# Reordering the ramp of a gated attention and feed-forward kernel: statistics, low parts and residuals of the first batches

**Profile.** One profiled execution on the slowest core, in us unless ns is written; L12 is line 12 of the kernel. 1 busy time (PEld: TensorE's weight loads), 2 busy tenths in 40 slices (PEclk: granted clock), 3 DMA queues, 4 the chain that ended last, 5 costly groups with the idle time before them and its releaser, 6 DMA issues.

```text
span 372.1 us, 6247 instructions
## 1 busy us (share of the span) xinstructions
PE 363.9 (98%) x2146; PEld 344.6 (93%) x2146; DVE 240.9 (65%) x722; ACT 170.2 (46%) x283; POOL 177.3 (48%) x114
## 2 busy tenths in 40 slices
PE   8999899899999999999999999999999999999996
PEld 8676889798998999999999989999999999999996
DVE  1378989799588357875579476793578745553401
ACT  1456986505644566425735258244664251044030
POOL 0017998148714943288414845078241880032510
PEclk9999999899999999999999999999999999999999
DMA  7999913314704290315603173131913110001102
GB/s 253 375 385 385 389 58 113 114 57 151 245 26 147 84 291 22 114 56 160 234 0 123 46 262 133 56 113 56 276 63 112 57 59 0 2 0 56 58 0 113
DMA packets 20866, 48.80 MB, mean 131 GB/s; under 512 B 2160, under 2 KB 6384, under 8 KB 20848
## 3 DMA queue, kind: packets, MB, share of 16 engines
q1 hardware_dynamic: 20528, 48.54, 37.1%
q10 hardware_dynamic: 320, 0.03, 0.1%
HBM read 40.18 MB, written 8.39 MB: 131 GB/s over the span
## 4 chain that ended last, share of the span: by engine, by line
PE 83%; DVE 8%; issue 3%; POOL 2%; ACT 1%; DMA 1%; POOLq 0%; DVEq 0%
PE bank L1182 57%; PE bank L1192 9%; PE bank L1298 5%; PE bank L1268 4%; PE bank L1229 2%; PE bank L1212 2%; DVE x L934 2%; DVE resid L840 1%; DVE x_stats L940 1%; DMA x_w<-in_x 1%; POOL cd_lo L480 1%; PE bank L1353 1%; PE bank L1238 1%; PE bank L1222 0%; DVE x_w L830 0%
## 5 line engine op out<-in xcount | busy, mean ns | idle before, releaser
L1182 PE MATMUL bank<-w_ext_hi,xt_hi 128*128 128x384 f32 (+1 forms) x384 | 132.6, 345 | 0.0
L1182 PE MATMUL bank<-w_ext_lo,xt_hi 128*128 128x384 f32 (+1 forms) x384 | 129.8, 338 | 0.0
L1182 PE MATMUL bank<-w_ext_hi,xt_lo 128*128 128x384 f32 (+1 forms) x384 | 129.7, 338 | 0.0
L1182 PEld LDWEIGHTS bank<-w_ext_hi,xt_hi 128*128 128x128 f32 x384 | 72.8, 190 | 0.8 <-ACT s_scaled L608 0.3
L1182 PEld LDWEIGHTS bank<-w_ext_hi,xt_lo 128*128 128x128 f32 x384 | 72.6, 189 | 0.3
L1182 PEld LDWEIGHTS bank<-w_ext_lo,xt_hi 128*128 128x128 f32 x384 | 72.5, 189 | 0.0
L503 POOL TENSOR_TENSOR fin<-fin,resid 128x1024 f32<-128x1024 f32 x15 | 36.0, 2399 | 28.0 <-ACT fin L652 19.8
L652 ACT ACTIVATE fin<-bank,fin_shift,fin_scale 128x384 f32<-128x384 f32 (+1 forms) x45 | 25.3, 632 | 39.5 <-PE bank L1298 25.4
L480 POOL TENSOR_TENSOR cd_lo<-cd_raw,cd_hi 128x1024 fp32r<-128x1024 f32 x10 | 23.8, 2399 | 28.5 <-ACT cd_hi L596 28.5
L626 ACT ACTIVATE y<-x,x_neg_mean 128x1024 f32<-128x1024 f32 x16 | 18.5, 1154 | 33.5 <-DVE x_var L947 32.8
L497 POOL TENSOR_TENSOR resid<-x,tf_bias 128x1024 f32<-128x1024 f32 x14 | 33.2, 2393 | 0.6
(11 more groups left out here) (140 smaller groups left out, 697.6 us busy)
## 6 DMA issues: line engine op xcount, KB each, us to landing
out<-fin SPq DMA_DIRECT2D x15, 512.0 KB, 2.7
cd_raw<-in_ctx_cols SPq DMA_DIRECT2D x14, 512.0 KB, 7.4
xd_raw<-in_x_cols SPq DMA_DIRECT2D x14, 512.0 KB, 8.2
cs_raw<-in_ctx SPq DMA_DIRECT2D x14, 512.0 KB, 6.0
x_w<-in_x SPq DMA_DIRECT2D x14, 512.0 KB, 3.3
w_ext_raw<-in_w_ext_t SPq DMA_DIRECT2D x4, 768.0 KB, 14.1
w_ext_raw<-in_w_ext_t SPq DMA_DIRECT2D x2, 784.0 KB, 11.6
cd_first<-in_ctx_cols SPq DMA_DIRECT2D x4, 256.0 KB, 4.6
```

The lines of the kernel that those rows point to most:

```text
L1182: last = nc.tensor.matmul(dst, w_at(weights[a], k), m_at(moving[c], k), start=(k == 0 and (a, c) == PARTS[0]), stop=(k == steps - 1 and (a ...
```

**Timings so far.**

| what | before |
|---|---|
| time of the profiled execution | 373.9 us |
| its span in the profile | 372.1 us |
| TensorE busy | 363.9 us, 98% |
| VectorE / ScalarE / GpSimd busy | 65% / 46% / 48% |
| chain that ended last | PE 83%, DVE 8%, issue 3% |
| granted TensorE clock, 40 to 52 us / 52 to 76 us / 76 to 96 us | 1.00 / 0.93 / 1.00 |
| TensorE busy, 20 to 40 us / 52 to 76 us / 130 to 345 us | 18.49 of 20 / 22.37 of 24 / 215.00 of 215 |
| x1 of batch 0 on VectorE, tile 0 / tile 1 | 1.28 / 1.92 us |
| first product of b_up (`rest_up` of batch 0, tile 0) starts | 64.88 us |

**Task.**

```python
# x, ctx: 8 x 256 x 1024 (batch, C, D)
xn = layernorm(x)
t, p, g = Wt @ ctx, Wp @ xn, Wg @ ctx           # per batch, over C
att = sum(p * g) per group of 32 rows           # 8 groups
y = blockdiag(Wz) @ (att * t)
y = (y - mu_group) * rsqrt(var_group + eps) * gn_w + gn_b + ctx
x1 = x + tanh(g_xattn) * y
h = layernorm(x1)
combine = renormalised top-2 of softmax(h @ W_router.T)     # 8 experts
lora = sum over experts of combine * (h @ A.T) @ B.T * 2    # rank 16
out = x1 + tanh(g_ffn) * (h @ W_base.T + b_base + lora)
```

**Change tried.** It alters only the order of work and the waits that go with it; the arithmetic is the same.

- VectorE takes all four y statistics of batch 0 before the scaled gate vector and the weighted sums.
- GpSimd splits two k-slices of the first weight chunk, then waits for the second x1 tile of batch 0 before it goes on; the first half of the second chunk comes after both rstd computations. The low part of b_up is made in two halves.
- ScalarE copies batch 0's second hct high part before `finish(0, 0)`.
- VectorE forms batch 1's first x1 tile and its statistics before the second residual of batch 0, and takes two low parts of batch 1's transposes before the first xd low part of batch 2.
- In the steps from batch 2 on, VectorE's second `hct_low` stands between the statistics of the two tiles of the next x.

```diff
@@ GpSimd
             rstd_group(0)
             pool.wait_ge(x1_ready, 1)
-            half_low(0, 0)
+            half_low(0, 0, 2)
+            pool.wait_ge(x1_ready, T)
+            half_low(0, 0, 2, 2)
             half_low(0, 1)
-            half_low(1, 0, 2)
             rstd_x(1)
-            half_low(1, 0, 2, 2)
             rstd_x1(0)
+            half_low(1, 0)
             half_low(1, 1)
...
             pool.wait_ge(up_hi, 1)
-            nc.gpsimd.tensor_tensor(b_up[1][:, :], b_up_raw[:, :], b_up[0][:, :].bitcast(F32), ALU.subtract)\
-                .then_inc(up_split, 1)
+            for h in range(HALVES):
+                at = slice(h * NF, (h + 1) * NF)
+                nc.gpsimd.tensor_tensor(b_up[1][:, at], b_up_raw[:, at], b_up[0][:, at].bitcast(F32), ALU.subtract)\
+                    .then_inc(up_split, 1)
@@ ScalarE
             x1_center(1, 0)
+            hct_high(0, 1)
             finish(0, 0)
-            hct_high(0, 1)
@@ VectorE, x1_sum
-                        dve.wait_ge(resid_ready, count(T, b, 0))
+                        dve.wait_ge(resid_ready, 1 if is_batch(b, 1) else count(T, b, 0))
+                elif is_batch(b, 1):
+                    dve.wait_ge(resid_ready, T)
@@ VectorE, batch 0
             y_stat(0, 1)
+            y_stat(0, 2)
+            y_stat(0, 3)
             dve.wait_ge(tanh_done, 1)
...
-            y_stat(0, 2)
             dve.wait_ge(wg_loaded, 16)
             att_sum(0, 0)
             att_sum(0, 1)
-            y_stat(0, 3)
             y_means(0)
@@ VectorE, batch 1
             gate(0, 1)
-            residual_early(0, 1)
             group_scalars(1)
             x1_sum(1, 0)
             group_shift(1)
             x1_stat(1, 0)
+            residual_early(0, 1)
             x1_sum(1, 1)
             hct_low(0, 1)
             x1_stat(1, 1)
-            xd_low(2, 0)
             xt_low(1, 0)
             xt_low(1, 1)
+            xd_low(2, 0)
             xd_low(2, 1)
@@ VectorE, ends
                 if prepare:
-                    next_stats(i + 1)
+                    next_stats(i + 1, 0)
                 hct_low(i - 1, 1)
                 if prepare:
+                    next_stats(i + 1, 1)
                     next_inputs(i + 1)
@@ TensorE, rest_up
-                    pe.wait_ge(up_split, 1)
+                    pe.wait_ge(up_split, HALVES)
```

More of the change, by code:

```diff
@@ L1107, in _, with next_stats @@
             y_means(2)
[L1109 to L1112, removed]
+            def next_stats(b, t):
+                x_stat(b, t)
+                x_scalars(b, t)
             def next_inputs(b):
```

**Predicted.** The change could act only in the ramp, since TensorE never waits from about 127 us to the tail. Gains of 1.1 + 0.8 = 1.9 us of 372.7 us gave 370.9 us, range 369.6 to 372.5.

**Effect.** The edit hardly moved the run time (-0.47%).

| what | before | after |
|---|---|---|
| median, 22 runs each | 373.63 us | 371.38 us |
| ratio of after to before | | 0.9953, 95% interval 0.994 to 0.9966 |
| profiled execution, its span | 373.9 us, 372.1 us | 371.44 us, 369.6 us |
| TensorE / VectorE busy | 363.9 / 240.9 us | 361.9 / 241.6 us |

The change makes the kernel faster by 0.47% (0.34 to 0.60%), about 1.75 us of 373.6 us. The ratio is taken over fast runs alone (two of the 22 before, at 380 us, were in a slower state), so it is not the quotient of the medians. The busy time of VectorE did not fall; what fell is waiting.

What follows compares the result with a forecast made beforehand.

Steps and rivals of the forecast that it cites:

- The first term: Ramp, batch 2's cs_lo, read by TensorE at 88.0 us: VectorE's lead of 1.1 us is what passes this point.
- the second: Behind batch 2's cs_lo: hct_lo no longer waits for the second x tile, so TensorE's 0.8 us wait goes whole.
- cs_lo of batch 2 lets only VectorE's lead pass: TensorE could gain more, but meets cs_lo, ending at 87.9 us and read at 88.0 us; only 1.1 us passes.
- VectorE runs about 1.1 us ahead: Batch 1 on VectorE: no 3.37 us residual before x1, no 1.76 us idle; x1 waits about 2 us; lead 1.1 us.
- GpSimd's pause moves its later work by 2 us: GpSimd in the ramp: group rstd from 60.55 to about 62.5 us, b_up's low part ending about 65.5, not 63.6 us.
- About 0.4 us of the first wait survives, then TensorE waits about 1 us for b_up: TensorE's 1.3 us wait for batch 0's transposes' low parts shrinks to 0.4 us; b_up, read at 64.88 us, may cost 1 us.
- The 0.8 us wait behind hct_lo goes whole: TensorE's later wait for the transposed gated product's low part: all 0.8 us goes, as hct_lo no longer waits for x.
- The clock: TensorE after its 1.4 us wait: the granted clock of 0.93 should recover, but that gain meets batch 2's cs_lo.

**Why the prediction came out right, and where its steps failed.**

The main cause of the gain is one moved line on ScalarE: the copy of batch 0's second hct high part ahead of the finish of tile 0. Alone, in the kernel before, it took the time down to a ratio of 0.9951 (0.9926 to 0.9975); the whole change measured 0.9953. VectorE had idled 1.76 us for that copy, ahead of a stretch in which it works without pause until cs_lo of batch 2, and TensorE had waited 1.4 us for the hct_lo made from it. Before the change TensorE and cs_lo reached the same point 0.1 us apart (88.03 and 87.89 us); the moved line brings both forward, and TensorE then waits 0.9 us for cs_lo. The order of x1 and residual on VectorE alone measured 0.9992 (0.9968 to 1.0017), batch 0's part alone (its y statistics, GpSimd's pause and new order, b_up in halves) 0.9999 (0.9974 to 1.0024), and hct_lo between the statistics alone 1.0003 (0.9987 to 1.0019).

- **The time.** Forecast 370.9 us within 369.6 to 372.5; measured 371.38 us. The sum was 1.1 + 0.8 us. The profile shows 1.85 us gained at cs_lo and 2.5 us in all; the timed gain is about 1.75 us. The first term was too small and the second did not hold by itself, and the two errors offset each other, so the close number is in part luck.
- **"cs_lo of batch 2 lets only VectorE's lead pass": right in the profiles.** TensorE was 3.35 us ahead in front of it and 1.85 us behind it. Statistics of 1.3 us added ahead of cs_lo delayed TensorE to 0.1 us after the new end of cs_lo.
- **"VectorE runs about 1.1 us ahead": mis-sized, and credited to the wrong work.** It ended cs_lo 1.81 us earlier. The forecast shared the lead between the new place of the residual and ScalarE's earlier copy. The residual did fall from 3.37 to 1.22 us, but x1, now in its place next to GpSimd's making of b_up's low part, rose from 1.28 to 2.11 us, and to 3.20 us when only the moves of batch 1 on VectorE and ScalarE were made. The collision changed its victim; with ScalarE's line alone the residual still took 3.38 us and nothing was lost.
- **"GpSimd's pause moves its later work by 2 us": failed.** The group rstd started at 60.83 instead of 60.55 us. The forecast let the pause through in full; but the six weight slices that GpSimd does behind the pause took 0.99 us each, where ten in a row had taken 1.18 us each, and the rstd of batch 0's x1 behind them 0.70 instead of 1.68 us. So x1 waited 0.84 us for the group rstd, not 2.
- **"About 0.4 us of the first wait survives, then TensorE waits about 1 us for b_up": half right.** Of the first wait 0.7 us survived. The lead was about 1.2 us at 50 us, since x_rstd came at 40.62 instead of 42.33 us and no longer held TensorE. The wait for b_up was 1.2 us and consumed it all.
- **"The 0.8 us wait behind hct_lo goes whole": failed.** It vanished from the profile, but alone the move gained nothing that could be measured, and in its profile 0.4 us came back as a wait for the second cs_lo of batch 3, where VectorE's sum of ctx and the first x tile had started ahead of GpSimd's small rstd. Besides, the wait is not in every execution: where the second x tile of batch 3 landed after 3.3 to 3.5 us instead of 4.3 to 4.8, as in the profiles with ScalarE's line alone and with VectorE's order for batch 1 alone, it did not arise even with the old order.
- **The clock.** That the lower clock would recover was right in the profile; the forecast gave it no gain behind cs_lo, and the runs of the kernel before show none. The profile before had a granted clock of 0.60 from 72 to 76 us, with products 0.32 instead of 0.17 us apart; with only hct_lo moved between the statistics, the same 1.4 us wait was followed by a clock of 1.00, and TensorE then merely waited 0.9 us in front of the products that read cs_lo. Of the runs of the kernel before that were timed beside the experiments, ten had a mean granted clock of 0.995, like the profiled one, and took 373.4 us in the mean; 26 at 1.00 took 373.5 us. In the kernel after, two at 0.994 and 0.995 took 373.4 and 373.6 us, where 15 at 1.00 took 371.5 us; what lowered the clock there is open.

These are the two stretches behind that wait in the kernel before (length; busy time and count of PE, of its weight loads, of VectorE, ScalarE and GpSimd; then the granted clock, DMA share and GB/s):

```profile
66.00:72.00 6.00, 4.37 (x28) 3.78 (x26) 4.12 (x13) 3.38 (x6) 1.27 (x1) 0.98 0.49 167
72.00:76.00 4.00, 4.00 (x18) 4.00 (x17) 3.92 (x10) 2.33 (x4) 0.00 (x0) 0.60 0.05 16
```

and the same stretches of the kernel after:

```profile
66.00:72.00 6.00, 6.00 (x41) 5.93 (x40) 5.31 (x11) 4.56 (x8) 1.29 (x1) 1.00 0.33 120
72.00:76.00 4.00, 4.00 (x25) 4.00 (x24) 4.00 (x5) 0.91 (x3) 0.00 (x0) 1.00 0.00 0
```

The slices from 66 to 76 us look like the whole story, 43 weight loads before against 64 after, but 1.5 of the 3.35 us of lead were waiting time a few microseconds later.

What stays open is how far the way through cs_lo carries. With batch 0's part alone VectorE still idled 1.77 us before hct_lo, yet it ended cs_lo at 86.09 us in the profile, as early as after the whole change, and the timed runs gained nothing; they scattered from 371.32 to 375.33 us, and why is not known. VectorE's order for batch 1 alone took 1.24 of the 1.76 us of idle time away without a gain that could be measured. Whether that order adds anything behind ScalarE's line is open too (with both, 0.9959, 0.994 to 0.9977): each profile with it has a pause of 0.46 us on VectorE ahead of the first cs_lo of batch 2 that the others do not have.

**What to carry to other kernels.**

When TensorE has several waits, ask which of its later waits is set by an engine that works without pause from here to there; idle time of that engine is worth a try first, and what TensorE saves at its earlier waits passes only as far as that engine comes earlier too. A profile of one execution is not enough to tell: here kernels with an earlier cs_lo in their profile showed no gain over ten or twelve runs. Before moving long work away from a collision, look at what takes its place beside the other engine. A short copy that another engine waits for belongs ahead of a long one that only frees buffers, and an order that wins a wait can lose a race for the start between two other operations.

**What the runs showed of the hardware.**

VectorE and GpSimd lengthen each other, and which of them pays depends on who starts first. Batch 0's second x1 on VectorE took 1.92 us beside GpSimd's weight slices and 1.28 us without them; cs_lo took 3.17 us when GpSimd's add had started before it and 1.23 us otherwise; a one-column x_shift took 2.35 us beside GpSimd's cs_lo, and GpSimd's one-column rstd 1.55 instead of 0.56 us beside a sum on VectorE. In one execution, a sum on VectorE took 6.09 us, from 53.57 us on, while GpSimd did its slices back to back until 58.58 us. Statistics, which read one tile, took 1.28 us beside GpSimd's slices and without them. The Trainium skill, "SBUF — State Buffer", section "Who interferes with whom", says that a VectorE instruction with two SBUF inputs and a GpSimd instruction that reads SBUF exclude each other for a whole instruction, the earlier one going first, while one with a single SBUF input, outside VectorE's two-port modes, does not take part. The 3.17 and 2.35 us on VectorE beside one instruction of GpSimd and the statistics' 1.28 us agree with it. The 6.09 us do not: that sum ended 1.1 us behind the last slice, so several slices went ahead of it and not one.

With 1.3 us of work added ahead of cs_lo the kernel took about 5 us longer. In its profile 1.9 us came from cs_lo running into GpSimd's add, and about 2.1 us from TensorE's 12 products at the lower of its two clock levels (1.2 instead of 2.4 GHz; 0.43 instead of about 0.23 us apart) after the 5 us wait. Waits of TensorE of 1.4 to 1.9 us were followed by a granted clock of 1.00 in all profiles here but one, where it was 0.60.
